# Two-layer convolution-sequence kernel on one core: the end of the feed-forward part written out with other buffers and banks, and the loop over images unrolled

### Which function is being tuned?

```
def layer0(x):                       # attention over all 4096 tokens of an image
    q, k, v = x @ w_q, x @ w_k, x @ w_v            # 24 columns each
    return x + gamma * (softmax(q @ k.T) @ v) @ w_o

def layer1(x):
    xn = layernorm(x) * norm_w + norm_b
    d = argmax(mlp(mean |differences of xn's channel mean, across and down|))
    s = scan(xn, d)                  # order of the tokens: rows, columns or flipped columns
    h = s @ fc1.T + fc1_b            # 384 columns
    h = conv1d(h, conv_w, 3 taps, depthwise) + conv_b
    return x + gelu(h) @ fc2.T + fc2_b             # token p of the sequence is added to token p of x
```

### What was edited?

The last three chunks of the feed-forward part are written out behind a shorter loop. Chunk 7's taps go to a third buffer. VectorE does the taps of chunks 6 and 7 ahead of the last maxima, and adds chunk 5 behind them. The output products of chunk 6 go to banks 4 and 5, those of chunk 7 to banks 2 and 3, and the next image's maximum row goes to bank 7 between the two halves of chunk 7. The next attention's first scores wait for the addition of chunk 6 (the new semaphore), and its second pair of scores for the maxima waits for the addition of chunk 7. The loop over images becomes a loop of the program that writes the kernel, so each engine's program holds seven images in a row; the loops inside an image stay.

```diff
-        T = sb("T", [P, 2, M1, CH])
+        T = sb("T", [P, 3, M1, CH])
...
+        late_added = sem("late_added")
...
-            return 3 if isinstance(j, int) and j == 0 else 7
+            return 7
...
+
+        def output_bank(c, h):
+
+            if isinstance(c, int) and c >= NCH - 2:
+                return (4, 2)[c - (NCH - 2)] + h
+            return 6 + h
...
-            with sp.Fori(0, B - 1) as b:
+            for b in range(B - 1):
                 attention(b)
...
-            with pool.Fori(0, B - 1) as b:
+            for b in range(B - 1):
                 attention(b)
...
-            def middle_tap(b, c, s):
-
-                act.wait_ge(fc2_done, b * (2 * NCH) + c * 2 + 2)
+            def middle_tap(b, c, u, s):
+
+                if s < 2:
+                    act.wait_ge(fc2_done, b * (2 * NCH) + c * 2 + 2)
                 act.wait_ge(h_ready, b * (NCH * M1) + c * M1 + 2 * M1)
                 for m in range(M1):
-                    ins = nc.scalar.activation(T[:, s, m, :], HB[:, s, m, 1:CH + 1], ACT.Identity,
+                    ins = nc.scalar.activation(T[:, s, m, :], HB[:, u, m, 1:CH + 1], ACT.Identity,
                                                bias=CB[:, m:m + 1], scale=CW[:, m, 1:2])
...
-                middle_tap(b, NCH - 1, 1)
+                middle_tap(b, NCH - 1, 1, 2)
                 gelu(b, NCH - 2, 0)
-                gelu(b, NCH - 1, 1)
+                gelu(b, NCH - 1, 2)
...
-            with act.Fori(0, B - 1) as b:
+            for b in range(B - 1):
                 attention(b)
                 turn(b, b + 1)
...
+            def first_tap(b, c, s, ts=None):
+                ts = s if ts is None else ts
...
-                    ins = nc.vector.scalar_tensor_tensor(T[:, s, m, :], HB[:, s, m, 0:CH], CW[:, m, 0:1], T[:, s, m, :],
+                    ins = nc.vector.scalar_tensor_tensor(T[:, ts, m, :], HB[:, s, m, 0:CH], CW[:, m, 0:1], T[:, ts, m, :],
...
                 ins.then_inc(tap, 1)
...
-                    ins = nc.vector.tensor_tensor(xv, PS[:, 6 + h, 0:2 * C].rearrange("p (t c) -> p t c", c=C), xv, ALU.add)
+                    ins = nc.vector.tensor_tensor(xv, PS[:, output_bank(c, h), 0:2 * C].rearrange("p (t c) -> p t c", c=C), xv, ALU.add)
...
-                with dve.Fori(0, NCH // 2 - 1) as i:
-                    for u in range(2):
-                        ahead(n, i + 1, (3 * u, 3 * u + 1))
-                        halos(b, i * 2 + (u + 2), u)
-                        last_tap(b, i * 2 + (u + 1), 1 - u)
-                        ahead(n, i + 1, (3 * u + 2,))
-                        add_layer1(b, i * 2 + u)
-                        first_tap(b, i * 2 + (u + 2), u)
-                end_ahead(n)
+
+                def chunk(i, u):
+                    ahead(n, i + 1, (3 * u, 3 * u + 1))
+                    halos(b, i * 2 + (u + 2), u)
+                    last_tap(b, i * 2 + (u + 1), 1 - u)
+                    ahead(n, i + 1, (3 * u + 2,))
+                    add_layer1(b, i * 2 + u)
+                    first_tap(b, i * 2 + (u + 2), u)
+
+                with dve.Fori(0, NCH // 2 - 2) as i:
+                    chunk(i, 0)
+                    chunk(i, 1)
+                chunk(NCH // 2 - 2, 0)
+
+                halos(b, NCH - 1, 1)
+                last_tap(b, NCH - 2, 0)
+                first_tap(b, NCH - 1, 1, 2)
+                ahead(n, QT - 1, (3,))
                 nc.vector.memset(HB[:, 1, :, CH + 1:CH + 2], 0.0).then_inc(halo, 1)
                 dve.wait_ge(halo, b * (NCH + 1) + NCH + 1)
-                last_tap(b, NCH - 1, 1)
+                last_tap(b, NCH - 1, 1, 2)
+                ahead(n, QT - 1, (4,), 2)
+                ahead(n, QT - 1, (5,))
+                add_layer1(b, NCH - 3)
+                end_ahead(n)
                 add_layer1(b, NCH - 2)
+                dve.wait_ge(out_ready, b * NCH + NCH)
+                dve.sem_inc(late_added, 1)
                 add_layer1(b, NCH - 1)
...
-            with dve.Fori(0, B - 1) as b:
+            for b in range(B - 1):
                 attention(b)
                 turn(b, b + 1)
                 feed_forward(b, b + 1)
...
                 for k in tiles:
+                    if bank is not None:
+                        scores_for_max(n, quarter * FIRST + k, k, quarter, bank, free)
+                        continue
...
+                        if isinstance(j, int) and j == 0 and u == 1:
+
+                            pe.wait_ge(out_ready, b * NCH + 1)
+                            carry(pe)
                         scores_for_max(b, j * (4 * QT) + (AHEAD + u), slot, u % QT, 2 * (u % 2), 1)
...
+                            if isinstance(j, int) and j == 0 and t == 0:
+
+                                pe.wait_ge(late_added, b + 1)
+                                carry(pe)
                             pe.wait_ge(exp_done, b * (NCH * NT) + j * NT + (t + 1))
...
                     pe.wait_ge(gelu_done, b * NCH + c + 1)
-
-                    pe.wait_ge(out_ready, b * NCH + c + 1)
+                    if output_bank(c, 0) == 6:
+
+                        pe.wait_ge(out_ready, b * NCH + c + 1)
+                    else:
+
+                        pe.wait_ge(h_ready, b * (NCH * M1) + (NCH * M1 + M1))
+                        if output_bank(c, 0) == 2 and n is not None:
+
+                            pe.wait_ge(max_done, n * PAIRS + (AHEAD - 1 + 2))
                     for h in range(2):
                         for t in range(2):
                             for m in range(M1):
-                                ins = nc.tensor.matmul(PS[:, 6 + h, t * C:(t + 1) * C],
+                                ins = nc.tensor.matmul(PS[:, output_bank(c, h), t * C:(t + 1) * C],
                                                        T[:, s, m, (2 * h + t) * P:(2 * h + t + 1) * P], W2[:, m, :],
                                                        start=(m == 0), stop=(m == M1 - 1))
                         ins.then_inc(fc2_done, 1)
                         if h < len(between):
-                            ahead(*between[h])
+                            if between[h] != "row":
+                                ahead(*between[h])
+                            elif n is not None:
+
+                                pe.wait_ge(out_ready, b * NCH + (NCH - 1))
+                                maximum_row(n, 0)
 
                 hidden(0)
...
-                with pe.Fori(0, NCH // 2 - 1) as i:
+                def early(i):
                     hidden(i * 2 + 2)
                     ahead(i + 1, (0,))
                     project_out(i * 2, 0, ((i + 1, (1,)), (i + 1, (2,))))
                     hidden(i * 2 + 3)
                     ahead(i + 1, (3,))
+
+                with pe.Fori(0, NCH // 2 - 2) as i:
+                    early(i)
                     project_out(i * 2 + 1, 1, ((i + 1, (4,)), (i + 1, (5,))))
-                project_out(NCH - 2, 0)
+                early(NCH // 2 - 2)
                 if n is not None:
 
                     pe.wait_ge(h_ready, b * (NCH * M1) + (NCH * M1 + M1))
-                    maximum_row(n, 0)
-                project_out(NCH - 1, 1)
+                    carry(pe)
+                project_out(NCH - 3, 1, ((QT - 1, (4,), 2, 1),))
+                project_out(NCH - 2, 0, ((QT - 1, (5,), 0, 1),))
+                project_out(NCH - 1, 2, ("row",))
...
-            with pe.Fori(0, B - 1) as b:
+            for b in range(B - 1):
                 attention(b)
                 direction = turn(b, b + 1)
                 feed_forward(b, b + 1, direction)
```

More of the change, by code:

```diff
@@ L496, in feed_forward @@
                 hidden_chunk(b, 0, 0)
-                middle_tap(b, 0, 0)
+                middle_tap(b, 0, 0, 0)
                 hidden_chunk(b, 1, 1)
@@ L500, in feed_forward @@
                     for u in range(2):
-                        middle_tap(b, i * 2 + (u + 1), 1 - u)
+                        middle_tap(b, i * 2 + (u + 1), 1 - u, 1 - u)
                         gelu(b, i * 2 + u, u)
                         hidden_chunk(b, i * 2 + (u + 2), u)
-                middle_tap(b, NCH - 1, 1)
+                middle_tap(b, NCH - 1, 1, 2)
                 gelu(b, NCH - 2, 0)
-                gelu(b, NCH - 1, 1)
+                gelu(b, NCH - 1, 2)
             turn(None, 0)
-            with act.Fori(0, B - 1) as b:
+            for b in range(B - 1):
                 attention(b)
@@ L707, in halos, with last_tap @@
                 dve.wait_ge(halo, b * (NCH + 1) + c + 1)
-            def first_tap(b, c, s):
+            def first_tap(b, c, s, ts=None):
+                ts = s if ts is None else ts
                 dve.wait_ge(mid_ready, b * NCH + c + 1)
                 for m in range(M1):
-                    ins = nc.vector.scalar_tensor_tensor(T[:, s, m, :], HB[:, s, m, 0:CH], CW[:, m, 0:1], T[:, s, m, :],
+                    ins = nc.vector.scalar_tensor_tensor(T[:, ts, m, :], HB[:, s, m, 0:CH], CW[:, m, 0:1], T[:, ts, m, :],
```

(22 more changed lines are left out.)

### Where does the old version spend its time?

One profiled execution on the slowest core, in us unless ns is written; L12 is line 12 of the kernel. 1 busy time (PEld: TensorE's weight loads), 2 busy tenths in 40 slices (PEclk: granted clock), 3 DMA queues, 4 the chain that ended last, 5 costly groups with the idle time before them and its releaser, 6 DMA issues. The chain is left out here.

```text
span 2839.0 us, 47744 instructions
## 1 busy us (share of the span) xinstructions
PE 2663.7 (94%) x12668; PEld 1491.0 (53%) x12668; DVE 1886.9 (66%) x2957; ACT 1949.1 (69%) x3324; POOL 407.4 (14%) x1356
## 2 busy tenths in 40 slices
PE   6999999998999998999989999999998999999978
PEld 3454465544655456554565545655455554555536
DVE  4786477755777467784667836787376874677725
ACT  3578756776567765777657786577865778567765
POOL 0022100221012200112001220012200222002220
PEclk8899999999999999999999999999999999999989
DMA  3000311012100121001210012100211002110001
GB/s 98 23 26 15 86 38 31 26 31 69 49 27 20 30 75 44 27 20 35 69 44 27 26 45 58 46 21 25 65 44 42 26 18 77 32 42 27 22 6 45
DMA packets 140936, 112.06 MB, mean 39 GB/s; under 512 B 9546, under 2 KB 135466, under 8 KB 140810
## 3 DMA queue, kind: packets, MB, share of 16 engines
q1 hardware_dynamic: 140810, 110.35, 13.7%
HBM read 51.60 MB, written 25.17 MB: 27 GB/s over the span
## 5 line engine op out<-in xcount | busy, mean ns | idle before, releaser
L563 DVE TENSOR_REDUCE MP<-PS 128x1 f32<-128x1024 f32 (+1 forms) x1024 | 1222.3, 1220 | 407.4 <-PE PS L838 406.7
L454 ACT ACTIVATE PE_<-PS 128x512 f32<-128x512 f32 x2048 | 1107.7, 596 | 387.6 <-PE PS L920 380.2
L920 PE MATMUL PS<-QA,KA 128*128 (+1 forms) x2048 | 735.0, 439 | 23.8 <-ACT PE_ L454 17.1
L838 PE MATMUL PS<-KA,QC 128*128 128x512 f32 (+1 forms) x2048 | 671.9, 432 | 48.4 <-DVE MP L563 45.3
L920 PEld LDWEIGHTS PS<-QA,KA 128*128 128x128 f32 x2048 | 349.9, 190 | 568.9 <-ACT PE_ L454 487.4
L892 PE MATMUL PS<-PE_,V 128*32 128x512 f32 x4096 | 550.2, 609 | 0.2
L838 PEld LDWEIGHTS PS<-KA,QC 128*128 128x128 f32 x2048 | 380.5, 195 | 158.3 <-DVE MP L563 74.5
L1027 PE MATMUL PS<-XNT,W 96*128 (+1 forms) x768 | 354.1, 616 | 4.5 <-issue 4.5
L1056 PE MATMUL PS<-W,T 128*128 128x192 f32 x1536 | 284.0, 339 | 45.8 <-DVE X L729 26.9
L329 POOL TENSOR_TENSOR TMP<-ST 128x4 f32<-128x4 f32 x192 | 36.2, 205 | 1978.9 <-DVE ST L597 1978.9
L1056 PEld LDWEIGHTS PS<-W,T 128*128 128x128 f32 x1536 | 265.4, 198 | 69.5 <-ACT T L493 61.5
(11 more groups left out here) (88 smaller groups left out, 1665.0 us busy)
## 6 DMA issues: line engine op xcount, KB each, us to landing
XL<-in_x SPq DMA_DIRECT2D x64, 384.0 KB, 3.5
XR<-in_x SPq DMA_DIRECT2D x64, 384.0 KB, 3.3
out_x<-X SPq DMA_DIRECT2D x64, 384.0 KB, 2.6
QC<-QA SPq DMA_DIRECT2D x208, 64.0 KB, 1.9
QA<-QA SPq DMA_DIRECT2D x64, 128.0 KB, 2.4
KA<-KA SPq DMA_DIRECT2D x64, 128.0 KB, 2.4
QC<-QA SPq DMA_DIRECT2D x8, 384.0 KB, 3.4
W<-in_fc SPq DMA_DIRECT2D x2, 288.0 KB
```

The lines of the kernel that those rows point to most:

```text
L454: nc.scalar.activation(PE_[:, t % PS_SLOTS, :], PS[:, score_bank(j, t), :], ACT.Exp).then_inc(exp_done, 1)
L563: nc.vector.tensor_reduce(where, PS[:, bank:bank + 2, :], AX.XY, ALU.max).then_inc(max_done, 1)
L838: ins = nc.tensor.matmul(PS[:, bank + h, :], QC[:, slot * P:(slot + 1) * P], keys, start=True, stop=True)
L920: nc.tensor.matmul(PS[:, score_bank(j, t), :], KA[:, t * P:(t + 1) * P], QA[:, bass.ds(j * CH, CH)], start=True, stop=True).then_inc(s2_do ...
```

### How long did it take before?

| what | value |
|---|---|
| median of three runs | 2841.41 us (2840.63 to 2846.02) |
| the profiled execution's own time | 2840.85 us |
| its span in the profile | 2839.0 us, 47744 instructions |
| mean granted TensorE clock | 0.966 of full speed |
| busy: TensorE, VectorE, ScalarE, GpSimd | 2663.7 (94%), 1886.9 (66%), 1949.1 (69%), 407.4 (14%) us |
| one pair of score products ahead at an image's end (2 products) | 0.77 us |
| one maximum over such a pair | 1.23 us |
| one set of taps on VectorE (3 instructions) | 2.08 us |
| the middle tap on ScalarE (3 instructions), one GELU | 2.23 us, 1.49 us |
| one chunk's hidden products, its output products | 5.33 us, 4.14 us |
| the maximum row's transposes | 0.60 us |

### What did the forecast say?

The prediction took TensorE as the bottleneck, kept waiting by VectorE at each image's feed-forward end. Seven images at 4.6 us (32 us) plus 5.3 us in the last sum to 37 us saved: 2804 us, range 2792 to 2820.

### Faster or slower?

Change in run time: -2.5%.

| | before | after |
|---|---|---|
| median, same chip | 2841.02 us | 2769.63 us |
| ratio, 95% interval | | 0.9752 (0.973 to 0.9774) |
| span of the profiled execution | 2839.0 us | 2766.4 us |
| instructions in the profile | 47744 | 44511 |
| mean granted TensorE clock | 0.966 | 0.977 |

The kernel is 71 us faster. From here on images are numbered 0 to 7, chunks of an image 0 to 7, and L numbers of the kernel after are 25 to 43 higher than those of before for the same TensorE instruction: the scores ahead are L863 (L838), the attention's scores L956 (L920), the hidden products L1063 (L1027), the output products L1099 (L1056).

The account below looks back on a forecast made before the run.

Parts of the forecast that it names:

- Step that held: the end of the feed-forward part was bound by a wait and not by work: End of each image's feed-forward part: TensorE waits on VectorE; reordering saves 4.6 us in seven images, 5.3 in the last.
- The new waits of attention on the late additions: Start of the next attention: waiting for the late additions could cost a microsecond or so an image.
- Step that failed: the price of the loop: Between two images: unrolling saves 0.7 of the 0.89 us issue gap at the loop's end, about 5 us a run.
- The rival that the prediction named: After inner loops and branches: late fetches of the longer program lose 60 us against 37, giving 2864 us; slower had chance 0.08.
- Step that held in part: attention keeps what the end gives: Attention after each image's end: bound by TensorE, it should keep the summed gain of 37 us.

### Why the prediction had the direction right and the size wrong

**The main cause.** The change is two changes. Unrolling the loop over images, alone, took the kernel from 2842.67 to 2799.32 us: 43 us. The written-out end, with the loop kept, took it to 2813.36 us: 29 us. Together they make 73 us, and the change measured 71 (2841.02 to 2769.63 us). The loop is the larger part in either order: on top of the written-out end, unrolling saves 44 us (2813.36 to 2769.63, with 2842.67 and 2841.02 for the kernel before beside them). Most of it is the price of the loop's return in TensorE's program: with that one program unrolled and the other four still looping, the kernel took 2806.17 us, 36.5 us less. Of the 37 us that the prediction added up, 33 were for the ends (29 measured with the end alone) and 5 for the loop (43 measured with the unrolling alone).

**Step that held: the end of the feed-forward part was bound by a wait and not by work.** The prediction added up the taps, GELU and output products behind the last hidden copy in their new order, and let the next attention start 4.6 us earlier in each of seven images: 3.9 us from the shorter end and 0.7 from the gap at the loop's end. In the last image it found 5.3 us. Measured from the start of chunk 7's hidden products to the last output product, the end shrank from 24.75 to 19.86 us in each of the seven, 4.9 us, and from 23.6 to 18.3 us in the last, 5.3 us. The wait of TensorE on VectorE's addition, 26.9 us over the run, is gone, and chunk 6's products no longer take 5.82 us. The sum was 1 us an image too slow, in part since it added the lengths of the rows, which overlap: a pair of score products of 0.76 us delayed the next output product by only 0.6 us (410.03 to 410.62). The new waits of attention on the late additions, which the prediction feared at a microsecond an image, cost nothing that can be seen: attention's first chunk took 26.3 us with the loop unrolled alone and 26.3 in six of eight images after.

**Step that failed: the price of the loop.** The prediction took the loop's end to be worth most of the idle time that the profile shows between two images, 0.7 of 0.89 us, and so about 5 us for the run. It is worth about 5.5 us at each of six returns, about 33 us for the run. A kernel with two images in each turn of the loop shows it, 1.15 us between the images and 4.4 in the first chunk behind the return: where the next image follows in a straight line, TensorE goes on at once and its first chunk of attention takes 24.9 us; where the loop returns, it stands 0.85 us ahead of the first scores and 1.5 to 2.1 us a few products later, the clock falls, and that chunk takes 29.1 to 29.5 us. With every engine's program unrolled 1.4 of the 5.5 us are lost again, as ScalarE's table load then stands in the way (26.3 us instead of 24.9 for the chunk). Most of this was hidden from a reader of the profile before in two ways. The second pause lies behind the first products of the next image and carried another engine's name: "1.91 <-DVE MP L563", where VectorE's maximum had ended 0.65 us earlier and the same products in images 0 and 7, which the loop's return does not reach, had no pause. And the rest was spread over slow products: the granted clock was 0.50 for 6.6 us from the end of the second pause on, and each product of 512 columns came every 0.43 us instead of every 0.23.

**What the return costs, by what the traces show.** TensorE's sequencer has a record for each branch at a loop's end. In the kernel before (times, shortest/median/longest ns, first and last start us; L1089 is the loop over images, L945 and L1069 are the loops over chunks inside an image):

```profile
L1089 PEldq COMPARE_BRANCH  x7: 67/3529/3882, 426.0 to 2514.6; - x7
L945 PEldq COMPARE_BRANCH  x40: 76/208/241, 138.2 to 2677.6; - x40
L1069 PEldq COMPARE_BRANCH  x24: 76/208/225, 370.7 to 2817.8; - x24
```

**The rival that the prediction named had the wrong sign.** It was that the longer program would be fetched late after every inner loop and branch and cost 60 us. The loops and branches inside an image stayed, and the stretches around them are as long after as before: 283.9 and 283.5 us in the turn, 536.4 and 535.8 us in the feed-forward chunks. The branches back over a chunk of attention took at most 0.24 us before and 0.26 after.

**Step that held in part: attention keeps what the end gives.** It does in chunks 0 to 6. But the end's 39.6 us in the stretches added only 29.7 us on top of the unrolling (2799.32 to 2769.63). Attention's chunk 7 took 23.0 us in nearly every image with the loop unrolled alone and 24.5 in five of eight images after, 7.2 us in all. In all eight images of the kernel after TensorE stands 1.4 us in that chunk, ahead of transposes that wait for ScalarE. The rows of image 1 (23.0 us) and image 2 (24.5 us), and the granted clock around them by the windows view:

```profile
629.90 0.61 PE L906 MATMUL PS<-ident,XN 128*96 128x128 f32 x4 [1.44 <-ACT XN L423]
966.17 1.06 PE L906 MATMUL PS<-ident,XN 128*96 128x128 f32 x4 [1.44 <-ACT XN L423]
```

```profile
628.03:631.43 3.40, 1.96 (x13) 0.67 (x13) 0.00 (x0) 3.16 (x7) 1.48 (x1) 1.00 0.00 0
965.60:969.00 3.40, 2.83 (x12) 0.84 (x12) 0.00 (x0) 2.00 (x4) 1.81 (x1) 0.51 0.01 2
```

In the five slow images the clock fell to its lower level for 3.4 us, in this wait or within 0.2 us behind it, and they took 1.5 us longer. In the other three the same wait left it at 1.00, and in all eight with the loop unrolled alone. Why it fell in some images was not settled. Over the run this chunk is as long after the change as before it (191.8 and 191.1 us), so it has no part in the 71 us.

With the loop kept, the end is worth 29.3 us mainly for another reason: the shorter end hides less of the return, and the time between the images grows from 5.6 to 14.1 us over the run.

**What is left of the unrolling.** Chunks 1 to 6 of attention took 163.5 us together with the image's number in a register and 162.3 with a constant; with TensorE's program alone unrolled, 162.7. That is 8 us of the run. Its cause stays open. With two images in a turn the six images whose number is in a register took 163.1 to 163.4 us, but the seventh, whose number is a constant, took 163.1 as well and only the last 162.3. So the register is not shown to be it; nor is the arithmetic for addresses and waits, for which only the 3233 fewer instructions speak.

### What carries over to other kernels?

Count the returns of an outer loop, and price one by laying the same stretch of an image inside the loop beside one outside it (first, last or written-out image), not by the "issue" gap alone: the pause can come some products later, under another engine's name, and slow the clock behind it. Read the branch's own record in the sequencer too. If the bottleneck engine's outer loop has few turns, unroll that engine's program first, and look again at where table loads land in the others. When one change shortens what runs in front of a branch, part of its gain can go into showing more of the branch.

### What did the runs show of the hardware that was not expected?

- One return of the loop over images cost TensorE two pauses, not one: 1.0 and 1.9 us before, 2.4 and 2.3 us where fewer products were queued in front of the branch. The branch itself stood 3.5 to 3.9 us in the sequencer, against at most 0.24 us for the branches of the loops inside an image.
- A table load of ScalarE took 1.28 us wherever it stood. In the rolled program it stood ahead of the copy of the maximum row, off the path; in the unrolled one ahead of the first exponential, where attention's first chunk took 26.3 us instead of 24.9. The Trainium skill, page "ScalarE: Activation LUTs", section "What ACT_TABLE_LOAD costs", has about 1283 ns for the load itself; the trace agrees.
- A releaser in the profile is the semaphore that came last, and a pause of the sequencer behind it is counted as that wait: 1.91 us were booked on VectorE at 780.91 us, 0.65 us after its instruction had ended.
